# Re-placing score, input product, routing and output steps in a two-layer LSTM kernel

## The chip, the cores and the metric

The kernel runs on one core of a Trainium2 chip. The metric is the device time of one execution in microseconds (us); the median of three runs before the change is 318.37 us (318.31 to 318.74). The engines are TensorE (PE: products, with weight loads as PEld), VectorE (DVE), ScalarE (ACT), GpSimd (POOL) and SyncE (SP: DMA issue). They run their own instruction queues in order and wait for one another by semaphores.

## The reference

Input x has 16 sequences of 128 time steps and 128 features. Two blocks follow each other, each an LSTM with a feed-forward part, each added to its input:

```python
def lstm(x, h0, Wx, Wh, b):              # both layers, hidden size 128
    xW = einsum('ntd,dg->tng', x, Wx) + b
    def step(h, c, xw_t):
        i, f, o, g = split(xw_t + h @ Wh, 4)
        c = sigmoid(f) * c + sigmoid(i) * tanh(g)
        h = sigmoid(o) * tanh(c)
        return h, c
    return scan(step, (h0, 0), xW)

def ffn0(xf):                            # one row per token
    cluster = argmax(calibrate(xf @ cluster_sigs.T))       # of 8
    tile = cluster * 8 + argmax(calibrate(xf @ sigs.T)[that cluster's 8])
    comp = tanh(gelu(xf @ compress_w1 + b1) @ compress_w2 + b2)
    hh = relu(comp @ spline_w1[tile] + spline_b1[tile])
    mag = hh @ spline_w2[tile] + spline_b2[tile]
    y = xf + mag * directions[tile] * output_scale
    return layernorm(y) * gamma + beta

def ffn1(x):
    s = x @ Win + bin                                      # 64 columns
    g = sum_h(relu(s * W1[:, h] + b1[:, h]) * W2[:, h]) + b2   # 16 terms
    return g @ Wout + bout

x = x + ffn0(lstm(x, cond, ...))
x = x + ffn1(lstm(x, cond, ...))
```

`calibrate` is a sigmoid followed by a piecewise linear curve with eight knots. All of it is fp32; the kernel keeps products exact enough by splitting weights into three bf16 parts and h into a high and a low fp16 part.

## The kernel before

**Rounds and halves.** The 128 time steps are cut into 16 chunks of 8 steps. A round has 16 halves: half 2s is step s of layer 0's chunk r, half 2s + 1 a step of layer 1, which runs some two and a half chunks behind (`lstm1_step`). There are 20 rounds, numbered from 0. Rounds 0 and 1 hold layer 0 alone, layer 1 starts in round 2 at half 5, both run to the end of round 15, and layer 1 alone runs to round 18.

**One half.** TensorE makes the state product: 12 products of 16 columns with the high part of h, then 8 with the low part (`h_part`, L560), on top of the input product that already lies in PSUM. ScalarE takes the gate tanh (L824); VectorE mixes (`mixed`, L1059) and updates the cell (`gates<-mixed`, L1066); ScalarE takes the cell tanh (L828); VectorE writes h's high part (L1072) and h itself (L1077); GpSimd subtracts them to get the low part (L444). The next half of the same layer needs both parts. Between them the other layer's half uses the engines.

**Fills.** All other work is put between these steps by hand, at a place for each engine. On TensorE a place is a half: `fill(r, half)` stands behind the state product of that half. On VectorE it is (half, which): 0 stands between mixing and cell update, 1 between cell update and h, 2 and 3 behind h. On ScalarE it is (half, late): 0 stands between gate tanh and cell tanh, 1 behind the cell tanh. A half from 16 on means the next round. An engine's queue is in order, so a fill that waits holds up all that stands behind it.

**Which fills the change touches.** Per chunk of layer 0, one round later: the score product (L581, five bf16 products, 448 columns together), ScalarE's tanh of it (L858), then routing, 15 small steps on VectorE (L1099 to L1148: `away`, `seg`, `gate_v`, `gate_m`, `ranks`, `rank_m` for the cluster, `sel`, `picked`, the same six for the tile, then `one_hot`) and two compression sums (L1082). GpSimd adds `in_cluster` (L463) as soon as the cluster's `rank_m` is there. Layer 0's output x1 (L1200) is turned on TensorE (L704), and four fp32 products of 128 columns per chunk (L537) bring it to layer 1's gates: the input groups, at the halves of `L1_X_AT`. Per chunk of layer 1: eight relus on ScalarE (L836) and eight sums `inner` on VectorE (L1160, L1163), a product with Wout (L648), and the output addition `add_up` (`o_tok`, L1208), after which SyncE stores.

**First rounds.** Two of the four gates' input products of layer 0 are made early, for two chunks at once: 14 fp32 products of 256 columns (`early_part`, L612), each copied out by ScalarE (`keep_early`, L811) before the next may start, at the places of `EARLY_AT` as (round, step). They use the PSUM bank of layer 1 that is opened last (`open_bank(1, 1)`), which waits for all 14.

Of the kernel before, what the change touches and what calls it, by code (L numbers as in the profile page):

```python
# [15 lines left out]
STEPS = 8  # L16
# [26 lines left out]
LAG1 = 2  # L43
EARLY_FROM, EARLY_GATES, GROUP = 2, 2, 2
EARLY_UNITS = (CHUNKS - EARLY_FROM) // GROUP * EARLY_GATES
EARLY_AT = [(0, s) for s in (0, 1, 2, 3, 6, 7)] + [(1, s) for s in (1, 2, 3, 5, 6, 7)] + [(2, 0), (2, 1)]

# [2 lines left out]

FIRST_ROUTE_AT = [(1, 1), (1, 2), (2, 0), (2, 1), (2, 2), (3, 0), (3, 1), (3, 2), (4, 0), (4, 1), (4, 2), (5, 0), (5, 1), (5, 2),
            (6, 0), (6, 1), (7, 1)]
ROUTE_AT = [(0, 1), (0, 2), (1, 0), (1, 1), (2, 0), (2, 1), (2, 2), (3, 0), (3, 1), (4, 0), (4, 1), (4, 2), (5, 0), (6, 0),
            (6, 1), (7, 0), (7, 0)]
SPLINE_AT = [(8, 1), (8, 2), (9, 0), (9, 1), (10, 0), (11, 1), (12, 1)]
AGGREGATE_AT = (10, 2)
INNER_AT = [(10, 1), (12, 2), (13, 1), (14, 2), (15, 1), (21, 1), (22, 2), (23, 1)]
INNER_LATE_AT = INNER_AT[:5] + [(18, 1), (20, 1), (20, 2)]  # L60
INNER_END_AT = [(9, 2), (11, 2), (12, 1), (13, 2), (14, 1), (15, 2), (16, 1), (17, 2)]
OUT_AT, OUT_END_AT = (11, 0), [(6, 2), (4, 1)]

FIRST_X_AT, L0_X_AT = [8, 9, 10, 11], [6, 12]
L1_X_AT = [14, 17, 18, 20]
TURN_H_AT = 5
FFN1_END_AT, FFN1_LAST_END_AT, FFN1_IN_AT, FFN1_IN_END_AT = 10, [6, 4], [8, 9], [7, 8]
TURN_TILE_AT, GATHER_AT, TURN_X1_AT, OUT_BIAS_AT, SCORE_BIAS_AT = 7, 8, 13, 3, 15

FIRST_TANHS_AT, TANHS_AT, GELU_AT, S1_AT, S1_END_AT = (1, 0), (0, 0), (2, 1), (9, 0), (7, 1)  # L70
H_TOK_AT, TILE_T_AT, SPLINE_ROW_AT, X1_T_AT = (6, 1), (7, 0), (8, 0), (13, 0)
RELU_END_AT = [(8, 0), (9, 1), (10, 0), (11, 1), (12, 0), (13, 1), (14, 0), (15, 1)]
RELU_AT = [(10, 0), (11, 0), (12, 0), (14, 0), (15, 0), (17, 0), (18, 0), (19, 0)]

BIAS0_AT, BIAS1_AT = [(4, 0), (5, 0)], [(6, 0), (8, 1)]
LAST = CHUNKS - 1
# [11 lines left out]
def steps_at(places, half, which):  # L88
    return [n for n, place in enumerate(places) if place == (half, which)]
# [59 lines left out]
def build(nc, io, out):  # L149
    with ExitStack() as ctx:  # L150
# [368 lines left out]
        def _(pe):  # L519
# [4 lines left out]
            def open_bank(l, p):  # L524

                for q in range(4):
                    opened = pe.matmul(pre[l][p][:, q].rearrange("d s b -> d (s b)"), ones3[:, :], ones3[:, :], start=(q == 0),
                                       stop=(q == 3), skip_group_check=True)
                opened.then_inc(bank_open, 1)
# [47 lines left out]
            def score(c, part):  # L577

                for wp in range(3 - part):
                    at = slice(SCORES if wp == 2 else 0, SCORES + CH)  # L580
                    mm = pe.matmul(ps_a[:, at], h_part_of(0, c.parity, part), score_wb[:, wp, at], start=False, stop=(part == 1),  # L581
                                   skip_group_check=True)
                return mm
# [32 lines left out]
            def fill(r, half):  # L616
                p = r.parity
                c0, cx, c1, c2 = r - 1, r - 2, r - 3, r - 4
                prepare = r.n < CHUNKS - 1
                if (r.n, half) == (2, 4):  # L620
                    pe.wait_ge(x_pre_ready, EARLY_UNITS)
                    open_bank(1, 1)
                if half == 0 and c0.real:

                    if c0.first:
                        pe.wait_ge(score_w_ready, 1)
                    for part in range(2):
                        if not r.real:
                            pe.wait_ge(part_ready[0][part], c0.count(STEPS, STEPS))
                        scored = score(c0, part)  # L630
                    scored.then_inc(scores_ready, 1)
                for c, at, bank in ((c0, half, 1 - p), (cx, half + 2 * STEPS, p)):

                    if c.real and at in L1_X_AT:
                        q = L1_X_AT.index(at)
                        if q == 0:
# [68 lines left out]
                if half == SCORE_BIAS_AT and r.real:  # L705
# [5 lines left out]
                    if c2.real:  # L711
                        pe.wait_ge(o_ready, c2.count(1, 1))
                    pe.matmul(ps_a[:, 0:SCORES + CH], ones3[:, :], biasb[:, 0:SCORES + CH], start=True, stop=False,
                              skip_group_check=True)
                if half % 2 == 0 and (r.n, half // 2) in EARLY_AT:
                    early_part(EARLY_AT.index((r.n, half // 2)))

# [46 lines left out]
        def _(act):  # L764
# [42 lines left out]
            def keep_early(unit):  # L807

                m, q = unit // EARLY_GATES, unit % EARLY_GATES
                act.wait_ge(x_pre_ps_ready, unit + 1)  # L810
                nc.scalar.activation(x_pre[:, GROUP * m:GROUP * (m + 1), q],  # L811
                                     pre[1][1][:, 0:GROUP].rearrange("d q s b -> d q (s b)"), ACT.Identity,
                                     bias=bias_q[:, 0, q:q + 1]).then_inc(x_pre_ready, 1)
# [25 lines left out]
            def fill(r, half, late):  # L839

                p, here = r.parity, (half, late)
                c0, c1, c2 = r - 1, r - 3, r - 4
                if r.k is None and r.n < 2 and late:
                    prepare_lstm1(2 * STEPS * r.n + half)
                if half % 2 == 1 and not late and (r.n, half // 2) in EARLY_AT:
                    keep_early(EARLY_AT.index((r.n, half // 2)))
                if here in (FIRST_BIAS_AT if r.first else BIAS0_AT) and r.n < CHUNKS - 1:
                    if here == BIAS0_AT[0] and r.n + 1 >= EARLY_FROM:
                        set_early(r - -1)
                    else:  # L850
                        set_bias(0, 1 - p, (FIRST_BIAS_AT if r.first else BIAS0_AT).index(here))
                if here in BIAS1_AT and c0.real:
                    set_bias(1, 1 - p, BIAS1_AT.index(here))
                if here == (FIRST_TANHS_AT if r.n <= 2 else TANHS_AT) and c0.real:
                    if c0.first:
                        act.wait_ge(temp_ready, 1)
                    act.wait_ge(scores_ready, c0.count(1, 1))
                    nc.scalar.activation(tanhs[:, :], ps_a[:, 0:SCORES], ACT.Tanh, scale=half_inv_temp[:, :]).then_inc(tanhs_ready, 1)  # L858
                if here == GELU_AT and c0.real:
                    if not c0.first:  # L860
                        act.wait_ge(comp_summed, c0.count(2))
                    nc.scalar.activation(gelu[:, 0:CH], ps_a[:, SCORES:SCORES + CH], ACT.Gelu).then_inc(gelu_ready, 1)
                if here == H_TOK_AT and c0.real:
                    act.wait_ge(h_tok_ps_ready, c0.count(1, 1))
                    nc.scalar.activation(h_tok[:, :], h_tok_ps, ACT.Identity).then_inc(h_tok_ready, 1)
                if here == TILE_T_AT and c0.real:
                    act.wait_ge(one_hot_ps_ready, c0.count(1, 1))
                    nc.scalar.activation(one_hot_t[:, :], turn_ps, ACT.Identity).then_inc(one_hot_t_ready, 1)  # L868
                if here == SPLINE_ROW_AT and c0.real:
                    act.wait_ge(comp_summed, c0.count(2, 2))  # L870
                    nc.scalar.activation(comp[:, :], comp_sum[:, :], ACT.Tanh).then_inc(comp_ready, 1)
                    act.wait_ge(gathered, c0.count(1, 1))
                    nc.scalar.activation(spline[:, :], ps_c[:, 0:C_DIR], ACT.Identity).then_inc(spline_ready, 1)
                if here == X1_T_AT and c0.real:
                    act.wait_ge(x1t_ps_ready, c0.count(1, 1))
                    nc.scalar.activation(x1_t[:, :], turn_ps, ACT.Identity).then_inc(x1t_ready, 1)  # L876
                if here == (S1_END_AT if c1.n == LAST - 1 else S1_AT) and c1.real and c1.n < LAST:
                    act.wait_ge(s1_ps_ready, c1.count(1, 1))
                    nc.scalar.activation(s1[:, :], ps_d[:, 0:TOK], ACT.Identity, bias=bin2[:, :]).then_inc(s1_ready, 1)
                for c, at in ((c1, half), (c2, half + 2 * STEPS)):  # L880
                    places = RELU_END_AT if c.n == LAST - 1 else RELU_AT
                    if c.real and c.n < LAST and (at, late) in places:
                        relu(c, places.index((at, late)))
# [26 lines left out]
        def _(dve):  # L910
# [339 lines left out]
            def fill(r, half, which):  # L1250

                c0, c1, c2 = r - 1, r - 3, r - 4
                for c, at in ((c1, half), (c2, half + 2 * STEPS)):
                    for j in steps_at(INNER_END_AT if c.n == LAST - 1 else INNER_LATE_AT if c.n == LAST - 2 else INNER_AT, at, which):
                        if c.real and c.n < LAST:
# [16 lines left out]
                if c0.real:  # L1272
                    for n in steps_at(FIRST_ROUTE_AT if r.n <= 2 else ROUTE_AT, half, which):
                        if n <= ONE_HOT:
# [63 lines left out]
```

## Time and profile before

| | us or share |
|---|---|
| median of 3 runs | 318.37 (318.31 to 318.74) |
| profiled execution | 318.42 |
| its span, first to last instruction | 316.6 |
| TensorE busy (PE) | 286.6, 91% of the span |
| VectorE busy (DVE) | 260.4, 82% |
| ScalarE busy (ACT) | 208.7, 66% |
| GpSimd busy (POOL) | 92.9, 29% |
| chain that ended last, by engine | PE 57%, DVE 30%, ACT 7%, issue 4% |
| mean granted TensorE clock | 0.573 of full speed, 0.5 from slice 7 of 40 on |

Busy shares are means over stages with different limits, and matmuls are pipelined with modelled ends, so 91% for PE does not say that TensorE is the bound everywhere. The chain of waits is followed back from the last instruction; its largest lines are the state product (L560, 34%), the input product (L537, 14%), and then VectorE's steps of the cell. A timeline row gives the start, the length, the engine and line, the operation with output and inputs, the shape and the count; brackets at its end say how long the engine stood idle before it and what ended that. DMA moves 18 GB/s on the mean and is at work in the first slices above all.

### The profile page before, as it was taken

To read this page: it belongs to the slowest core of one execution; us is meant where nothing else is said; L and a number is where in the kernel's file an instruction comes from. 1 tells how busy PE (TensorE), PEld (TensorE's weight loads), DVE (VectorE), ACT (ScalarE), POOL (GpSimd) and SP (SyncE) were. 2 spreads that over 40 slices of the span, in tenths; PEclk is the share of its full clock that TensorE was granted. 3 is DMA by queue.
4 is the path that set the end of the run, shared out by engine and by line. 5 is a ranking of instruction groups with operands and counts; after the bars stand their busy time and mean duration, and the time that the engine had idled before them with its cause. 6 is when DMAs were issued, how large, how long until landed. Compare 5 with 4: busy or idle time off the path is not lost.

```text
span 316.6 us, 14769 instructions
## 1 busy us (share of the span) xinstructions
PE 286.6 (91%) x5730; PEld 252.3 (80%) x5730; DVE 260.4 (82%) x1681; ACT 208.7 (66%) x857; POOL 92.9 (29%) x374
## 2 busy tenths in 40 slices
PE   5998898999999999999999999999999999866644
PEld 5566677889898998989999999999999998755533
DVE  3677688788989898998989898989898989875575
ACT  4545455577777777777777777777777776655551
POOL 3323344232322223232323232323232322212242
PEclk9999995555555555555555555555555555555555
DMA  4550000000000000000000000000000000000000
GB/s 137 151 162 15 2 2 3 2 4 3 3 13 2 11 4 11 4 12 3 11 4 11 2 11 5 11 2 12 4 3 14 2 11 4 11 1 10 10 2 18
DMA packets 7841, 5.62 MB, mean 18 GB/s; under 512 B 3416, under 2 KB 6747, under 8 KB 7771
## 3 DMA queue, kind: packets, MB, share of 16 engines
q1 hardware_dynamic: 7451, 4.40, 5.1%
q8 instruction: 45, 0.74, 1.0%
q10 hardware_dynamic: 320, 0.27, 0.3%
q14 instruction: 25, 0.20, 0.2%
HBM read 3.62 MB, written 1.05 MB: 15 GB/s over the span
## 4 chain that ended last, share of the span: by engine, by line
PE 57%; DVE 30%; ACT 7%; issue 4%; DMA 1%; POOL 0%; DVEq 0%; ACTq 0%
PE pre L560 34%; PE pre L537 14%; DVE h_high L1072 5%; DVE mixed L1059 5%; DVE gates L1066 4%; DVE inner L1163 3%; ACT gates L824 3%; ACT cell_tanh L828 3%; DVE h_now L1077 2%; PE ps_b L704 2%; PE pre L612 2%; PE ps_a L581 2%; DVE one_hot L1148 1%; DVE inner L1160 1%; DVE y L1184 1%
## 5 line engine op out<-in xcount | busy, mean ns | idle before, releaser
L560 PEld LDWEIGHTS pre<-h_high,whb 128*128 128x128 bf16 x3048 | 112.9, 107 | 48.3 <-DVE h_high L1072 37.7
L560 PE MATMUL pre<-h_high,whb 128*128 128x16 f16 x3048 | 127.0, 177 | 21.1 <-DVE h_high L1072 20.1
L444 POOL TENSOR_TENSOR h_low<-h_now,h_high 128x16 f16<-128x16 f32 x256 | 58.4, 228 | 212.2 <-DVE h_now L1077 210.7
L560 PE MATMUL pre<-h_low,whb 128*128 128x16 f16 x2032 | 95.2, 176 | 0.1
L828 ACT ACTIVATE cell_tanh<-gates 128x16 f32<-128x16 f32 x256 | 55.4, 216 | 50.5 <-DVE gates L1066 40.4
L824 ACT ACTIVATE gates<-pre 128x64 f32<-128x64 f32 x256 | 56.7, 221 | 38.6 <-PE pre L560 35.1
L560 PEld LDWEIGHTS pre<-h_low,whb 128*128 128x128 bf16 x2032 | 73.9, 105 | 1.1 <-POOL h_low L444 0.2
L537 PE MATMUL pre<-x_t,wx 128*128 128x128 f32 x192 | 71.9, 482 | 0.4 <-ACT x_t L876 0.4
L1059 DVE SCALAR_TENSOR_TENSOR mixed<-gates 128x48 f32<-128x48 f32 x256 | 53.7, 210 | 20.8 <-ACT gates L824 18.6
L1072 DVE TENSOR_TENSOR h_high<-mixed,cell_tanh 128x16 f16<-128x16 f32 x256 | 45.3, 177 | 21.7 <-ACT cell_tanh L828 14.3
L836 ACT ACTIVATE relus<-s,kb,kw 128x128 f32<-128x128 f32 x120 | 57.6, 483 | 0.0
L537 PEld LDWEIGHTS pre<-x_t,wx 128*128 128x128 f32 x192 | 47.2, 307 | 0.8 <-ACT x_t L876 0.7
L1066 DVE SCALAR_TENSOR_TENSOR gates<-mixed 128x16 f32<-128x16 f32 x256 | 44.5, 174 | 3.8
L1077 DVE TENSOR_TENSOR h_now<-mixed,cell_tanh 128x16 f32<-128x16 f32 x256 | 43.4, 170 | 0.0
L1163 DVE SCALAR_TENSOR_TENSOR inner<-relus,kw,inner 128x128 f32<-128x128 f32 x105 | 36.4, 347 | 0.2
L804 ACT ACTIVATE pre<-bias_q 128x256 f32<-128x256 f32 x48 | 18.1, 377 | 0.0
L612 PE MATMUL pre<-x_t,wx 128*128 128x256 f32 x28 | 15.1, 641 | 0.0
L648 PE MATMUL ps_a<-wout,inner 128*128 128x128 f32 x26 | 10.0, 490 | 0.0
L471 POOL TENSOR_TENSOR rstd<-var_eps,minus_half 128x1 f32<-128x1 f32 x16 | 9.3, 581 | 1.3
L599 PE MATMUL ps_c<-tableb,one_hot_t 128*128 128x193 bf16 x32 | 7.8, 346 | 0.6 <-ACT one_hot_t L868 0.6
L811 ACT ACTIVATE x_pre<-pre,bias_q 128x256 f32<-128x256 f32 x14 | 6.6, 471 | 2.2 <-PE pre L612 1.5
L593 PE MATMUL ps_d<-h_high,win2b 128*128 128x128 f16 x45 | 7.9, 313 | 0.0
(182 smaller groups left out, 311.1 us busy)
## 6 DMA issues: line engine op xcount, KB each, us to landing
x_beta<-in_x_tokens SPq DMA_DIRECT2D x4, 256.0 KB, 4.1
x_t<-in_x_turned SPq DMA_DIRECT2D x5, 192.0 KB, 3.6
out_x<-o_tok SPq DMA_DIRECT2D x15, 64.0 KB
wh<-in_L_cond_Wh SPq DMA_DIRECT2D x2, 256.0 KB, 3.1
wx<-in_L_cond_Wx ACTq DMA_DIRECT2D x1, 256.0 KB, 3.3
wx<-in_L_cond_Wx SPq DMA_DIRECT2D x1, 256.0 KB, 3.5
x_t<-in_x_turned SPq DMA_DIRECT2D x1, 64.0 KB, 3.1
beta<-in_L_ffn_norm_beta SPq DMA_DIRECT2D x1, 64.0 KB, 3.2
```

Of the source, the lines that this page charges most:

```text
L444: nc.gpsimd.tensor_tensor(h_low[l][p][:, now], h_now[l][:, :], h_high[l][p][:, now], ALU.subtract).then_inc(part_ready[l][1], 1)
L537: pe.matmul(bank, wx[l][:, g * D:(g + 1) * D], src, start=False, stop=False, skip_group_check=True)
L560: mm = pe.matmul(pre[l][p][:, q, s], whb[l][:, wp, g * D:(g + 1) * D], h_part_of(l, was, part, before), start=False, stop=True, skip_group ...
L612: pe.matmul(pre[1][1][:, 0:GROUP].rearrange("d q s b -> d (q s b)"), wx[0][:, g * D:(g + 1) * D], x_t[:, at].rearrange("d c t -> d (c t)") ...
L824: nc.scalar.activation(gates[l][:, IFO:IFO + 4], pre[l][c.parity][:, :, s], ACT.Tanh).then_inc(gates_ready[l], 1)
L828: nc.scalar.activation(cell_tanh[l][:, :], gates[l][:, CELL], ACT.Tanh, scale=0.5).then_inc(tanh_ready[l], 1)
L836: nc.scalar.activation(relus[:, j, :], s1[:, :], ACT.Relu, bias=kb1[:, j:j + 1], scale=kw1[:, j:j + 1]).then_inc(relus_ready, 1)
L1059: nc.vector.scalar_tensor_tensor(out=mixed[l][:, :], in0=gates[l][:, IFO:IFO + 3], scalar=1.0, in1=gates[l][:, OPEN:CELL + 1:4], op0=ALU.a ...
L1066: nc.vector.scalar_tensor_tensor(out=gates[l][:, CELL], in0=mixed[l][:, 2], scalar=0.5, in1=mixed[l][:, 1], op0=ALU.mult, op1=ALU.add).the ...
L1072: nc.vector.tensor_tensor(h_high[l][c.parity][:, s * B:(s + 1) * B], mixed[l][:, 0], cell_tanh[l][:, :], ALU.mult).then_inc(part_ready[l][ ...
L1077: nc.vector.tensor_tensor(h_now[l][:, :], mixed[l][:, 0], cell_tanh[l][:, :], ALU.mult).then_inc(h_ready[l], 1)
L1163: nc.vector.scalar_tensor_tensor(out=inner[:, :], in0=relus[:, j, :], scalar=kw2[:, j:j + 1], in1=inner[:, :], op0=ALU.mult, op1=ALU.add). ...
```

## The change

It edits tables of places, and three lines of code that read them.

```diff
-EARLY_AT = [(0, s) for s in (0, 1, 2, 3, 6, 7)] + [(1, s) for s in (1, 2, 3, 5, 6, 7)] + [(2, 0), (2, 1)]
+EARLY_AT = [(0, s) for s in (0, 1, 2, 3, 6, 7)] + [(1, s) for s in range(1, STEPS)] + [(2, 0)]
...
-ROUTE_AT = [(0, 1), (0, 2), (1, 0), (1, 1), (2, 0), (2, 1), (2, 2), (3, 0), (3, 1), (4, 0), (4, 1), (4, 2), (5, 0), (6, 0),
+ROUTE_AT = [(1, 1), (2, 0), (2, 1), (2, 1), (2, 2), (3, 0), (3, 1), (4, 0), (4, 1), (4, 2), (5, 0), (5, 1), (5, 1), (6, 0),
             (6, 1), (7, 0), (7, 0)]
...
-INNER_AT = [(10, 1), (12, 2), (13, 1), (14, 2), (15, 1), (21, 1), (22, 2), (23, 1)]
+INNER_AT = [(10, 1), (12, 2), (14, 1), (14, 2), (15, 1), (16, 1), (22, 2), (23, 1)]
-OUT_AT, OUT_END_AT = (11, 0), [(6, 2), (4, 1)]
+OUT_AT, OUT_END_AT = (13, 1), [(6, 2), (4, 1)]
-L1_X_AT = [14, 17, 18, 20]
+L1_X_AT = [14, 16, 18, 20]
...
-TURN_TILE_AT, GATHER_AT, TURN_X1_AT, OUT_BIAS_AT, SCORE_BIAS_AT = 7, 8, 13, 3, 15
-
-FIRST_TANHS_AT, TANHS_AT, GELU_AT, S1_AT, S1_END_AT = (1, 0), (0, 0), (2, 1), (9, 0), (7, 1)
+TURN_TILE_AT, GATHER_AT, TURN_X1_AT, OUT_BIAS_AT, SCORE_AT, SCORE_BIAS_AT = 7, 8, 13, 3, 1, 15
+
+TANHS_AT, GELU_AT, S1_AT, S1_END_AT = (1, 0), (2, 1), (9, 0), (7, 1)
-RELU_AT = [(10, 0), (11, 0), (12, 0), (14, 0), (15, 0), (17, 0), (18, 0), (19, 0)]
+RELU_AT = [(10, 0), (11, 0), (12, 0), (14, 0), (15, 0), (16, 0), (18, 0), (19, 0)]
...
-                if (r.n, half) == (2, 4):
+                if (r.n, half) == (2, 2):
                     pe.wait_ge(x_pre_ready, EARLY_UNITS)
                     open_bank(1, 1)
-                if half == 0 and c0.real:
+                if half == SCORE_AT and c0.real:
...
-                if here == (FIRST_TANHS_AT if r.n <= 2 else TANHS_AT) and c0.real:
+                if here == TANHS_AT and c0.real:
```

Rounds 1 and 2 keep their own routing table, and the tanh of the scores had its new place there already.

TensorE, halves 0 and 1 of round 3: what is moved, as a difference (- before, + now). `pre` is the gates' PSUM, the number behind a name the parity of the buffer, not the layer.

```order
 L560 MATMUL pre_1<-h_low_0,whb 128x16 x8
+L537 MATMUL pre_1<-x_t,wx 128x128
+L560 MATMUL pre_0<-h_high_0,whb 128x16 x12
+L560 MATMUL pre_0<-h_low_0,whb 128x16 x8
 L581 MATMUL ps_a<-score_wb,h_high_0 128x104 x2
 L581 MATMUL ps_a<-score_wb,h_high_0 128x32
 L581 MATMUL ps_a<-score_wb,h_low_0 128x104 x2
-L560 MATMUL pre_0<-h_high_0,whb 128x16 x12
-L560 MATMUL pre_0<-h_low_0,whb 128x16 x8
-L537 MATMUL pre_1<-x_t,wx 128x128
```

The input product now stands ahead of layer 1's state product of half 1, the score behind it. Behind these rows comes the state product of half 2, and behind that half 2's own input product, in both kernels.

VectorE, half 2 of a steady round before (layer 0):

```order
L1059 SCALAR_TENSOR_TENSOR mixed<-gates 128x48
L1114 SCALAR_TENSOR_TENSOR ranks<-gate_v,gate_m,rank 128x8
L1066 SCALAR_TENSOR_TENSOR gates<-mixed 128x16
L1117 TENSOR_REDUCE rank_m<-ranks 128x1
L1072 TENSOR_TENSOR h_high_1<-mixed,cell_tanh 128x16
L1077 TENSOR_TENSOR h_now<-mixed,cell_tanh 128x16
L1131 SCALAR_TENSOR_TENSOR sel<-rank,rank_m,tanhs 128x8x8
```

and the same half now:

```order
L1059 SCALAR_TENSOR_TENSOR mixed<-gates 128x48
L1102 SCALAR_TENSOR_TENSOR seg<-away,bends 128x56
L1066 SCALAR_TENSOR_TENSOR gates<-mixed 128x16
L1105 TENSOR_REDUCE gate_v<-seg 128x8
L1112 TENSOR_REDUCE gate_m<-gate_v 128x1
L1072 TENSOR_TENSOR h_high_1<-mixed,cell_tanh 128x16
L1077 TENSOR_TENSOR h_now<-mixed,cell_tanh 128x16
L1114 SCALAR_TENSOR_TENSOR ranks<-gate_v,gate_m,rank 128x8
```

Routing stands two steps further back, and two steps that depend on each other now lie between the cell update and h; half 5 has such a pair too (`gate_m` and `ranks` of the tile).

VectorE, half 11 before (layer 1), with the output addition between mixing and cell update:

```order
L1059 SCALAR_TENSOR_TENSOR mixed<-gates 128x48
L1208 TENSOR_TENSOR o_tok<-ps_a,x_tok 128x128
L1066 SCALAR_TENSOR_TENSOR gates<-mixed 128x16
L1193 SCALAR_TENSOR_TENSOR centred<-y,mean_var,gamma 128x128
L1072 TENSOR_TENSOR h_high_0<-mixed,cell_tanh 128x16
```

and half 13 now, where it stands between cell update and h:

```order
L1059 SCALAR_TENSOR_TENSOR mixed<-gates 128x48
L1066 SCALAR_TENSOR_TENSOR gates<-mixed 128x16
L1208 TENSOR_TENSOR o_tok<-ps_a,x_tok 128x128
L1072 TENSOR_TENSOR h_high_0<-mixed,cell_tanh 128x16
L1077 TENSOR_TENSOR h_now<-mixed,cell_tanh 128x16
```

The inner sum that stood there has moved on to half 14's gap, and the one of half 5 to half 0's.

## Rows read from the trace of the kernel before

**Rows 1.** Timeline, ScalarE, round 11: gate tanhs (start us, us, engine, operation).

```profile
190.58 0.22 ACT L824 ACTIVATE gates<-pre 128x64 f32<-128x64 f32 x1
...
191.71 0.22 ACT L824 ACTIVATE gates<-pre 128x64 f32<-128x64 f32 x1 [0.20 <-PE pre L560]
...
192.86 0.22 ACT L824 ACTIVATE gates<-pre 128x64 f32<-128x64 f32 x1 [0.22 <-PE pre L560]
...
194.86 0.23 ACT L824 ACTIVATE gates<-pre 128x64 f32<-128x64 f32 x1
...
203.11 0.21 ACT L824 ACTIVATE gates<-pre 128x64 f32<-128x64 f32 x1
...
207.25 0.22 ACT L824 ACTIVATE gates<-pre 128x64 f32<-128x64 f32 x1
```

**Rows 2.** Timeline, TensorE, halves 0 to 2 of round 11.

```profile
190.40 0.36 PE L581 MATMUL ps_a<-score_wb,h_high 128*128 128x104 bf16 x3
190.60 0.34 PE L581 MATMUL ps_a<-score_wb,h_low 128*128 128x104 bf16 x2
190.91 0.49 PE L560 MATMUL pre<-h_high,whb 128*128 128x16 f16 x12
...
191.53 0.77 PE L537 MATMUL pre<-x_t,wx 128*128 128x128 f32 x2
192.09 0.51 PE L560 MATMUL pre<-h_high,whb 128*128 128x16 f16 x12
...
192.67 0.78 PE L537 MATMUL pre<-x_t,wx 128*128 128x128 f32 x2
```

**Rows 3.** Timeline, VectorE, halves 0 to 2 of round 11.

```profile
190.67 0.18 DVE L1072 TENSOR_TENSOR h_high<-mixed,cell_tanh 128x16 f16<-128x16 f32 x1
...
191.54 0.18 DVE L1072 TENSOR_TENSOR h_high<-mixed,cell_tanh 128x16 f16<-128x16 f32 x1
...
192.09 0.20 DVE L1105 TENSOR_REDUCE gate_v<-seg 128x8 f32<-128x56 f32 x1
192.21 0.17 DVE L1066 SCALAR_TENSOR_TENSOR gates<-mixed 128x16 f32<-128x16 f32 x1
192.33 0.16 DVE L1112 TENSOR_REDUCE gate_m<-gate_v 128x1 f32<-128x8 f32 x1
192.67 0.17 DVE L1072 TENSOR_TENSOR h_high<-mixed,cell_tanh 128x16 f16<-128x16 f32 x1 [0.18 <-ACT cell_tanh L828]
...
193.11 0.21 DVE L1059 SCALAR_TENSOR_TENSOR mixed<-gates 128x48 f32<-128x48 f32 x1 [0.19 <-ACT gates L824]
193.24 0.22 DVE L1114 SCALAR_TENSOR_TENSOR ranks<-gate_v,gate_m,rank 128x8 f32<-128x8 f32 x1
```

**Rows 4.** Timeline, VectorE and TensorE, halves 11 to 13 of round 11.

```profile
202.60 0.28 DVE L1208 TENSOR_TENSOR o_tok<-ps_a,x_tok 128x128 f32<-128x128 f32 x1
...
203.42 0.20 DVE L1059 SCALAR_TENSOR_TENSOR mixed<-gates 128x48 f32<-128x48 f32 x1
...
203.77 0.35 DVE L1200 SCALAR_TENSOR_TENSOR x_tok<-centred,rstd,x_beta 128x128 f32<-128x128 f32 x1
...
204.18 0.47 PE L704 MATMUL ps_b<-ident,x_tok 128*128 128x128 f32 x1
```

**Rows 5.** Timeline, TensorE, step 4 of round 1.

```profile
32.20 0.48 PE L599 MATMUL ps_c<-tableb,one_hot_t 128*128 128x193 bf16 x2 [0.20 <-ACT one_hot_t L868]
33.36 0.49 PE L560 MATMUL pre<-h_high,whb 128*128 128x16 f16 x12 [0.68 <-DVE h_high L1072]
```

**Rows 6.** Timeline, GpSimd and VectorE, in round 2 and in round 11.

```profile
47.01 0.52 POOL L480 TENSOR_TENSOR x_beta<-x_beta,beta 128x128 f32<-128x128 f32 x1
47.13 0.43 DVE L1066 SCALAR_TENSOR_TENSOR gates<-mixed 128x16 f32<-128x16 f32 x1
...
195.51 0.21 DVE L1105 TENSOR_REDUCE gate_v<-seg 128x8 f32<-128x56 f32 x1
195.54 0.34 POOL L463 TENSOR_SCALAR in_cluster<-rank,rank_m 128x16 f32<-128x16 f32 x1
```

## The prediction

> **What bounds the kernel now.** I read the chain of waits on the page first: more than half of it is TensorE's products on the previous state, and behind them VectorE's steps of the cell. That says two recurrences share TensorE, not which of the two things, the length of one recurrence's chain or TensorE's queue, ends last in which half. So I went to the timeline of one steady round, round 11, engine by engine, and measured each half from the start of its gate tanh to the start of the next.
>
> Round 11 runs from 190.58 to 207.25, 16.67 us, or 2.08 per pair of halves [rows 1]. The reader is to see two kinds of pair. Layer 0's step from half 2 to half 4 takes 194.86 - 192.86 = 2.00, the shortest that I found while both layers run. The step from half 0 to half 2 takes 192.86 - 190.58 = 2.28 [rows 1, 3]. Its cell work is short (gate tanh 190.58 to the end of h, 191.54 + 0.18 = 191.72, 1.14), and layer 0's next state product starts at 192.09, 0.37 behind that h, where a product that only waits for its h starts 0.06 behind it (190.91 behind 190.85): the pair is long by TensorE's queue [rows 1 to 3]. There the queue shows why: after the score of half 0 TensorE starts the next state product at 190.91 only because h of the half before ends at 190.67 + 0.18 = 190.85; then, in halves 1 and 2, it runs two fp32 input products without a pause, 0.56 each (191.53 to 192.09) plus 0.58 for the state product behind (192.09 to 192.67) [rows 2, 3]. One half has a wait, and the next two have none: the work is there, but in the wrong order.
>
> **The exchange of score and input product.** Nothing is added; the input product moves in front of layer 1's state product of half 1, the score behind it. I take over the start of the fill at 190.40 [rows 2].
> - Half 0 now: 190.40 + 0.56 = 190.96. The wait for h (190.85) is covered, with about 0.05 paid instead. State product 0.58: 191.54, against 191.53 before. Nothing gained or lost.
> - Half 1 now: the score. Its first three products, 240 columns, take 190.60 - 190.40 = 0.20, so its 448 columns take 0.37. 191.54 + 0.37 = 191.91, later than h of half 0 (191.72), so TensorE still doesn't wait. State product 0.58: 192.49.
> - Half 2's input product starts at 192.49 instead of 192.67: 0.18 earlier [rows 2]. From there layer 0's chain (2.00) and all that follows is the same work 0.18 earlier, since no row in the steady rounds hangs on a DMA.
>
> The score was never timed with a full queue behind it: at most it takes 190.91 - 190.40 = 0.51, which includes the wait, and that would leave 0.04; with a state product 0.03 shorter, as behind bf16 work, the gain is 0.21. I take 0.18, from the nearest rows. Below zero only the chain could take it, which is the slow rival below. It applies where both layers run and a score is there: rounds 3 to 15, 13 rounds: 13 x 0.18 = 2.34.
>
> On ScalarE the tanh of the scores moves with them by one half, and one relu takes its place. The half that had the tanh had a chain of 1.14, the one with the relu 191.71 to 192.67 + 0.17, 1.13 [rows 1, 3]: swapped, the same.
>
> **Routing's places.** Fourteen small VectorE steps start one half later and end where they did, so two gaps between cell update and h now hold two dependent steps: half 2 (sum and maximum) and half 5 (maximum and ranks). The gap: cell update at 192.21, the step behind it at 192.33 (+0.12), h at 192.67 (+0.46) [rows 3]. Two steps in half 2: the sum from +0.12, its successor 0.24 later as at 192.09 and 192.33, so +0.36, ending at +0.52; h may start 0.08 before an earlier step's end (192.21 against 192.09 + 0.20): +0.44, just inside +0.46. In half 5: +0.12 + 0.16 + 0.04 = +0.32, the ranks' 0.22 to +0.54, minus 0.08: +0.46, nothing to spare [rows 3]. I cost both at nothing; hidden by the cell tanh. If the cover fails, 0.16 + 0.04 = 0.20 each. Halves 3 and 4 get one step each of a length that halves 1 to 5 had before: nothing. The inner sum that leaves half 5 goes into the gap of half 0, which held a score step, and its relu is issued in that half too, ahead of the cell tanh, as in half 1 before: nothing.
>
> **The output addition.** In half 11 it stands between mixing and cell update (0.28 at 202.60), so h and all behind it come late: half 12's mixing starts 203.42 - 203.11 = 0.31 after its gate tanh, where 193.11 - 192.86 = 0.25 is usual [rows 1, 3, 4]. Half 12's late steps end in x1, at 203.77 + 0.35 = 204.12, and TensorE's turn of x1 starts at 204.18 [rows 4]: 0.06 behind it, the lag that a product has behind the h it waited for (190.91 behind 190.85), so the turn waits for x1. The next layer-0 step stands behind that turn. So 0.05 per round comes back, in rounds 4 to 15: 12 x 0.05 = 0.60; bounds 0 and 0.06. In its new gap, half 13, it replaces an inner sum and is shorter: nothing. The store leaves two halves later and nothing waits for it before the end.
>
> **The early product and the opened bank.** One fp32 product of 256 columns now also runs in step 4 of round 1, behind the gather at 32.20 [rows 5]. TensorE idles 0.68 there until h at 33.36. Gather until 32.20 + 0.48 = 32.68 at most; the product has twice the columns of the input product of 0.56 [rows 2], so 1.12 at most: 33.80. That is between 0 and 0.44 late; but the gather's 0.48 holds its drain (the score's first three show 0.36 for 0.20 of queue, rows 2), and the idle time takes most of the rest: I take 0.1. Opening the fourth bank moves from a half that starts layer 1 to one with a free queue; what it frees is followed by VectorE's queue and I count 0, up to 0.2 gained.
>
> **Sum.** Against the profiled execution's own 318.42 (span 316.6 and 1.8 around it; the median is 318.37): -2.34 - 0.60 + 0.10 = -2.84, 315.6. A steady round falls from 16.67 to 16.44.
>
> **Rivals.**
> - The score fills its slot: at 0.51 the exchange gives 0.04, so 318.42 - 13 x 0.04 - 0.60 + 0.10 = 317.4. For: half 0 has no row that separates it from the wait. Against: 240 columns in 0.20.
> - GpSimd's in_cluster holds VectorE up. In half 4 it runs from 195.54 for 0.34, and the new step in that gap, with two inputs from SBUF, belongs where the sum of 195.51 stands now [rows 6]. Which starts first is decided by 0.03 us. If GpSimd does, the step starts at 195.88 and takes 0.22; h could start at 196.10 - 0.08 = 196.02 instead of 195.86, 0.16 late: 13 x 0.16 = 2.1, 317.7, about no change. For: at 47.13 a cell update took 0.43 where 0.17 is usual, under GpSimd's 0.52 addition [rows 3, 6]. Against: that addition had 128 columns, this one 16. The Trainium skill (SBUF — State Buffer, section "SBUF: two separate sides") says that VectorE with two SBUF inputs and GpSimd lock a shared port pair, the first for its whole instruction; the row at 47.13 agrees for the large addition, and no row here shows it for in_cluster.
> - Slower: the two full gaps overrun. Both have 0.00 to 0.02 to spare by my sum; if each dependent step costs a little more, the second stands before h and h comes 0.20 late, in layer 0 (half 2) and in layer 1 (half 5); TensorE's queue is in order, so each layer's delay is passed to the other: 13 x 0.40 = 5.2, and 315.6 + 5.2 = 320.8. It decides from the point where a pair ends more than 0.54 after the cell update starts.
>
> **How the numbers follow.** The measurement can tell about 0.2%, 0.64 us, from no change: faster is below 317.73, slower above 319.01. The forecast gets 0.70 (its own range 315.0, from 0.21 and 0.06, to 316.6, from 0.13 with 0.02 and the 0.44 of step 4), the filled slot 0.10 (faster), GpSimd 0.10 (at the edge, counted as the same), the overrun 0.10 (slower). Faster 0.80, same 0.10, slower 0.10. The range 314.8 to 317.8 holds the first three and leaves out the overrun.
>
> **What would show it.** Right: in round 11 half 0 to half 2 falls from 2.28 to about 2.10, two input products no longer stand in neighbouring halves, the wait of 0.05 to 0.1 ahead of half 1's state product is gone, and half 12's mixing follows its gate tanh by 0.25. Gate tanh to the end of h stays near 1.14 in halves 2 and 5. Wrong: h of halves 2, 4 or 5 later than 1.2 after the gate tanh, a score of more than 0.45, or steady rounds that are as long as before while halves 0 to 2 are shorter.

## The result and the profile after

The median is 314.71 us (314.24 to 315.23, five runs) against 318.37 of the kernel before in the same comparison (317.96 to 318.74): ratio 0.9886, 95% interval 0.9872 to 0.9899. That is 3.66 us less where 2.8 less was forecast, and 0.09 us below the lower end of the forecast's range. The profiled execution took 314.93, inside the range and 3.49 less than the profiled execution before. The starts of the gate tanhs (first of all, first of round 3, first of round 16) split these 3.49: 0.14 comes from the start, 0.57 is lost in rounds 0 to 2 (57.77 - 7.36 = 50.41 against 57.34 - 7.50 = 49.84), 3.85 is gained in rounds 3 to 15 (271.54 - 57.77 against 274.96 - 57.34), and 0.07 behind them. So the steady rounds gave a third more than forecast (3.85 against 2.94), and the first rounds took 0.57 instead of 0.10.

The page's head, of the kernel after:

```profile
span 313.1 us, 14769 instructions
...
PE 284.5 (91%) x5730; PEld 255.1 (81%) x5730; DVE 263.5 (84%) x1681; ACT 209.1 (67%) x857; POOL 95.4 (30%) x374
...
PE 57%; DVE 31%; ACT 7%; issue 4%; POOL 1%; POOLq 0%; DVEq 0%; ACTq 0%
```

Busy shares and the chain by engine hardly move (TensorE 91% and 57% in both); a change of order inside a round doesn't show there. The timeline of round 11 does. ScalarE's gate tanhs, the answer to [rows 1] (halves 0, 1, 2 and 4, and half 0 of round 12):

```profile
188.69 0.22 ACT L824 ACTIVATE gates<-pre 128x64 f32<-128x64 f32 x1
...
189.84 0.22 ACT L824 ACTIVATE gates<-pre 128x64 f32<-128x64 f32 x1 [0.22 <-PE pre L560]
...
190.75 0.22 ACT L824 ACTIVATE gates<-pre 128x64 f32<-128x64 f32 x1
...
192.75 0.22 ACT L824 ACTIVATE gates<-pre 128x64 f32<-128x64 f32 x1
...
205.07 0.22 ACT L824 ACTIVATE gates<-pre 128x64 f32<-128x64 f32 x1
```

The round takes 205.07 - 188.69 = 16.38 instead of 16.67. Half 0 to half 2 is 2.06 instead of 2.28 (on the mean over rounds 3 to 13 it is 0.21 less); half 2 to half 4 is 2.00, as before. TensorE in the same halves, the answer to [rows 2]:

```profile
188.51 0.78 PE L537 MATMUL pre<-x_t,wx 128*128 128x128 f32 x2
189.08 0.51 PE L560 MATMUL pre<-h_high,whb 128*128 128x16 f16 x12
...
189.66 0.36 PE L581 MATMUL ps_a<-score_wb,h_high 128*128 128x104 bf16 x3
189.85 0.34 PE L581 MATMUL ps_a<-score_wb,h_low 128*128 128x104 bf16 x2
189.99 0.51 PE L560 MATMUL pre<-h_high,whb 128*128 128x16 f16 x12
...
190.56 0.77 PE L537 MATMUL pre<-x_t,wx 128*128 128x128 f32 x2
```

Now nothing waits: 0.57 for the input product, 0.58 for the state product, 0.33 for the score (189.66 to 189.99), 0.57 for the next state product, 2.05 in all, where 190.40 to 192.67 was 2.27. The forecast had 2.09. The difference is the score: 0.33, not 0.37. I had scaled 240 columns in 0.20 to 448 in 0.37; here the first three take 0.19 (189.66 to 189.85) and the last two, 208 columns, only 0.14. [rows 2] could not tell it, as the state product behind the score waits there. The trace of the kernel before holds a sign of it: its fifth score product starts 0.04 behind the fourth, which starts at 190.60, where 104 columns by my scaling take 0.09.

```profile
190.64 0.29 PE L581 MATMUL ps_a<-score_wb,h_low 128*128 128x104 bf16 x1
```

VectorE in halves 2 and 4 and GpSimd beside half 4, which answer to [rows 3, 6]:

```profile
191.26 0.18 DVE L1066 SCALAR_TENSOR_TENSOR gates<-mixed 128x16 f32<-128x16 f32 x1
191.37 0.21 DVE L1105 TENSOR_REDUCE gate_v<-seg 128x8 f32<-128x56 f32 x1
191.62 0.16 DVE L1112 TENSOR_REDUCE gate_m<-gate_v 128x1 f32<-128x8 f32 x1
191.72 0.17 DVE L1072 TENSOR_TENSOR h_high<-mixed,cell_tanh 128x16 f16<-128x16 f32 x1
...
193.38 0.38 POOL L463 TENSOR_SCALAR in_cluster<-rank,rank_m 128x16 f32<-128x16 f32 x1
193.39 0.24 DVE L1099 SCALAR_TENSOR_TENSOR away<-picked,kpos 128x56 f32<-128x56 f32 x1
...
193.72 0.17 DVE L1072 TENSOR_TENSOR h_high<-mixed,cell_tanh 128x16 f16<-128x16 f32 x1
```

In half 2 the second step ends 191.62 + 0.16 - 191.26 = 0.52 behind the start of the cell update and h starts at +0.46: both as the forecast had them. In half 4 h ends 193.72 + 0.17 - 192.75 = 1.14 behind the gate tanh; before it was 195.86 + 0.18 - 194.86 = 1.18 (that h is shown with the routing run below). Over rounds 3 to 13 the halves 3 to 5 take 2.87 together where they took 2.90, and my sum did not have these 0.03. Not all of it belongs to the edit: runs 2, 3 and 6 below keep routing's old places, and their profiled executions take 2.89 there. So 0.02 to 0.03.

VectorE and TensorE in halves 11 and 12, with ScalarE's gate tanh of half 12, which answer to [rows 4]:

```profile
200.57 0.17 DVE L1066 SCALAR_TENSOR_TENSOR gates<-mixed 128x16 f32<-128x16 f32 x1
...
200.95 0.22 ACT L824 ACTIVATE gates<-pre 128x64 f32<-128x64 f32 x1
...
201.21 0.21 DVE L1059 SCALAR_TENSOR_TENSOR mixed<-gates 128x48 f32<-128x48 f32 x1
...
201.57 0.34 DVE L1200 SCALAR_TENSOR_TENSOR x_tok<-centred,rstd,x_beta 128x128 f32<-128x128 f32 x1
...
201.97 0.48 PE L704 MATMUL ps_b<-ident,x_tok 128*128 128x128 f32 x1
```

The mixing of half 12 follows its gate tanh by 201.21 - 200.95 = 0.26 instead of 0.31, and the turn of x1 still starts 0.06 behind x1 (201.57 + 0.34 = 201.91). Over rounds 4 to 13 the halves 11 to 13 take 2.98 together where they took 3.04: 0.06 per round, the upper bound of the term that the forecast took as 0.05.

### The profile page after: what moved, and what is told of

It is laid out like the page before. It is cut to its first block, busy times and chain, and to the rows that moved or that the text cites. A ratio compares the mean times of both kernels' runs of the same rounds, so it can differ in the third digit from the quotient of the medians.

```text
span 313.1 us, 14769 instructions
## 1 busy us (share of the span) xinstructions
PE 284.5 (91%) x5730; PEld 255.1 (81%) x5730; DVE 263.5 (84%) x1681; ACT 209.1 (67%) x857; POOL 95.4 (30%) x374
## 4 chain that ended last, share of the span: by engine, by line
PE 57%; DVE 31%; ACT 7%; issue 4%; POOL 1%; POOLq 0%; DVEq 0%; ACTq 0%
PE pre L560 32%; PE pre L537 14%; DVE mixed L1059 6%; DVE h_high L1072 5%; DVE gates L1066 4%; PE pre L612 3%; ACT gates L824 3%; ACT cell_tanh L828 2%; DVE h_now L1077 2%; DVE inner L1163 2%; PE ps_b L704 2%; PE ps_a L581 2%; DVE one_hot L1148 1%; DVE inner L1160 1%; DVE y L1184 1%
## 5 line engine op out<-in xcount | busy, mean ns | idle before, releaser
L537 PE MATMUL pre<-x_t,wx 128*128 128x128 f32 x192 | 73.1, 486 | 0.4 <-ACT x_t L876 0.4
L612 PE MATMUL pre<-x_t,wx 128*128 128x256 f32 x28 | 16.2, 683 | 0.1
L471 POOL TENSOR_TENSOR rstd<-var_eps,minus_half 128x1 f32<-128x1 f32 x16 | 10.5, 659 | 1.3
L480 POOL TENSOR_TENSOR x_beta<-x_beta,beta 128x128 f32<-128x128 f32 x16 | 7.9, 495 | 0.0
```

Of the source, the lines that this page charges most:

```text
L537: pe.matmul(bank, wx[l][:, g * D:(g + 1) * D], src, start=False, stop=False, skip_group_check=True)
L612: pe.matmul(pre[1][1][:, 0:GROUP].rearrange("d q s b -> d (q s b)"), wx[0][:, g * D:(g + 1) * D], x_t[:, at].rearrange("d c t -> d (c t)") ...
```

## The experiments

Eleven runs in three groups, each group beside the kernel before on the same chip. Its median there was 318.38 in the first group, 318.31 in the second, 318.84 in the third, so what follows speaks of differences within a group. The theory after the result was: in the steady rounds the score is shorter than I had taken it and routing's new places give a little of their own; in the first rounds the early products cost half a microsecond. Runs 3 and 4 refuted the last point; from then on the theory was that what is lost there is TensorE's pace in that execution. The rivals: the score fills its slot and the gain is elsewhere; the parts gain only together.

**1. The exchange with what has to move for it** (output addition and first rounds as before):

```diff
-L1_X_AT = [14, 17, 18, 20]
+L1_X_AT = [14, 16, 18, 20]
+SCORE_AT = 1
-TANHS_AT = (0, 0)
+TANHS_AT = (1, 0)
+ROUTE_AT = [(1, 1), (2, 0), (2, 1), (2, 1), (2, 2), ...]
 OUT_AT = (11, 0)
```

> The exchange with all that has to move for it (score in half 1, input product in half 0, tanh of the scores, routing's places, one relu, one inner sum); the output addition stays in half 11 and the first rounds are those of the kernel before. Theory (the score takes 0.33 us in a full queue and the new routing places give 0.03 more per round): half 0 to half 2 falls from 2.27 to 2.05, halves 3 to 5 together by 0.03, 13 x 0.24 = 3.1, 315.2 us, and round 3 starts where it did before. Rival A (my forecast's 0.18 and nothing else, the rest of the gain is from the first rounds or the output addition): 316.0. Rival B (the two parts gain only together, as the output's delay eats part of the exchange's gain): 316.5 or more.

Measured: 315.67 (314.97 to 315.70), ratio 0.9914 (0.9901 to 0.9927), 2.71 less. A steady round is 16.40 against 16.65, 13 x 0.25 = 3.2 where the theory had 3.1; but rounds 0 to 2 took 50.38 in this execution, half a microsecond more than the profiled one before, with the early products' table of before (the score stands in half 1 there too). So the steady part came as the theory said, and round 3 did not start where it did before; the first rounds are the question of runs 6 and 8.

**2. The output addition alone.**

```diff
-INNER_AT = [(10, 1), (12, 2), (13, 1), (14, 2), ...
+INNER_AT = [(10, 1), (12, 2), (14, 1), (14, 2), ...
-OUT_AT, OUT_END_AT = (11, 0), [(6, 2), (4, 1)]
+OUT_AT, OUT_END_AT = (13, 1), [(6, 2), (4, 1)]
```

> Only the output addition moves from half 11 to the gap of half 13, with the inner sum that it displaces. Theory: h of half 11 comes 0.08 earlier and the halves 11 to 13 together lose 0.05 to 0.06 per round in rounds 4 to 15: 318.37 - 12 x 0.055 = 317.7 us. Rival (in the order of before, the full queue of halves 1 and 2 takes it back): 318.3.

Measured: 317.46, ratio 0.9979 (0.9970 to 0.9987), which is 0.41 to 0.96 less (the medians are 0.92 apart). The round goes from 16.65 to 16.57. The step holds alone, and the two parts add up: by the ratios 2.74 + 0.67 = 3.4, against 3.6 for the whole change, whose interval alone is wider than the difference. The rival that they gain only together falls.

**3. The early products and the opened bank alone.**

```diff
-EARLY_AT = ... [(1, s) for s in (1, 2, 3, 5, 6, 7)] + [(2, 0), (2, 1)]
+EARLY_AT = ... [(1, s) for s in range(1, STEPS)] + [(2, 0)]
-                if (r.n, half) == (2, 4):
+                if (r.n, half) == (2, 2):
```

> Only the early products and the opened bank are changed, the steady rounds are those of before. Theory (the early products of the first rounds cost what the changed kernel's first rounds are longer by, 57.77 - 7.36 against 57.34 - 7.50, 0.57 us): 318.9 us, with the extra time in step 7 of round 1 and step 0 of round 2. Rival A (the cost was that execution's TensorE clock, which rose later, and not the new places): within 0.2 of 318.4. Rival B (the queue of round 2, where the score now stands behind the early product): no extra time here, since the score is in half 0 ahead of it, 318.2.

Measured: 317.90, ratio 0.9989 (0.9980 to 0.9997): 0.1 to 0.6 faster, not slower. My theory for this run fell. Rival B's 318.2 lies in that interval, rival A's "within 0.2 of 318.4" only touches it. Its rounds 0 to 2 took 56.91 - 7.32 = 49.59, the least of all the profiled executions.

**4. The change without that part.**

```diff
-EARLY_AT = ... [(1, s) for s in range(1, STEPS)] + [(2, 0)]
+EARLY_AT = ... [(1, s) for s in (1, 2, 3, 5, 6, 7)] + [(2, 0), (2, 1)]
-                if (r.n, half) == (2, 2):
+                if (r.n, half) == (2, 4):
```

> The changed kernel with the first rounds' early products and the opened bank put back as before. Theory (they cost 0.4 to 0.6 in the changed kernel): 314.2 us, with round 3 starting at 57.3 instead of 57.8. Rival (it is where the score stands in round 2, or the clock of that execution): 314.7, round 3 still starts at 57.7.

Measured: 314.42 (313.97 to 314.75), ratio 0.9879 (0.9866 to 0.9892), 3.96 less than before. The time is what the theory said, and yet round 3 starts at 57.68, which is what the rival said: the first rounds are as long without the early product. With run 3 it speaks against a fixed cost of half a microsecond for the early products; runs 10 and 11 repeat it side by side.

**5. Routing's new places alone**, with score and input product in the order of before:

```diff
-L1_X_AT = [14, 16, 18, 20]
+L1_X_AT = [14, 17, 18, 20]
-SCORE_AT = 1
+SCORE_AT = 0
```

(against run 1.)

> The kernel before with only routing's new places (with the tanh of the scores one half later, one relu and one inner sum that give way); score and input product stand in the order of before. Theory: halves 3 to 5 get 0.03 shorter as in the changed kernel and halves 0 and 1 stay at 1.12 and 1.15: 13 x 0.03 = 0.4, 318.0 us. Rival A (that gain hangs on the exchange): 318.4. Rival B (the full gaps of halves 2 and 5 overrun by 0.20 each): 323.6.

Measured: 317.98, ratio 0.9988 (0.9979 to 0.9998), 0.06 to 0.67 less. Its gate tanhs of halves 3 and 6 in round 11, and then VectorE of the kernel before in half 4:

```profile
193.98 0.22 ACT L824 ACTIVATE gates<-pre 128x64 f32<-128x64 f32 x1
...
196.84 0.22 ACT L824 ACTIVATE gates<-pre 128x64 f32<-128x64 f32 x1
```

```profile
195.39 0.19 DVE L1066 SCALAR_TENSOR_TENSOR gates<-mixed 128x16 f32<-128x16 f32 x1
...
195.86 0.18 DVE L1072 TENSOR_TENSOR h_high<-mixed,cell_tanh 128x16 f16<-128x16 f32 x1
```

Half 3 to half 6 takes 196.84 - 193.98 = 2.86, on the mean over rounds 3 to 13 2.87, against 2.90 in the kernel before. Halves 0 to 2 are untouched (1.12, 1.15 and 1.15). The second fence is the half 4 of before: h at 195.86, 0.47 behind the cell update. Beside the 2.89 of runs 2, 3 and 6, which have routing's old places too, it is 0.02. So the places alone give 0.02 to 0.03 in these halves, 0.3 to 0.4 us over 13 rounds; which of the moved steps gives it, or whether the relu and the inner sum that give way do, no run separates.

**6. The score twice, in the order of before.**

```diff
                         scored = score(c0, part)
+                        if 3 <= r.n <= 15:
+                            scored = score(c0, part)
```

> The kernel before with the five score products run twice in rounds 3 to 15 (the scores come out doubled). Theory (five of them take 0.33 in a full queue, and half 0 has a wait of some 0.18 ahead of the state product): the second set ends at 190.40 + 0.66 = 191.06 where the state product started at 190.91, so 0.12 to 0.15 per round, 13 x 0.135 = 1.8, 320.1 us. Rival (the score fills its slot of 0.51): 13 x 0.51 = 6.6, 325.0 us.

Measured: 320.25 (320.18 to 320.67), ratio 1.0063 (1.0049 to 1.0077), 1.94 more. TensorE in half 0 of its round 11:

```profile
192.06 0.56 PE L581 MATMUL ps_a<-score_wb,h_high 128*128 128x104 bf16 x6
192.46 0.51 PE L581 MATMUL ps_a<-score_wb,h_low 128*128 128x104 bf16 x4
192.77 0.51 PE L560 MATMUL pre<-h_high,whb 128*128 128x16 f16 x12
...
193.34 0.78 PE L537 MATMUL pre<-x_t,wx 128*128 128x128 f32 x2
```

Two scores take 0.71, where one and its wait took 190.91 - 190.40 = 0.51 [rows 2]; the round gets 0.14 longer (16.79). The slot of 0.51 was 0.33 of work and 0.18 of wait. And the state product behind takes 0.57 (192.77 to 193.34) where it took 0.62 with h late (190.91 to 191.53). In the kernel before, GpSimd's low part of h came late as well:

```profile
191.02 0.22 POOL L444 TENSOR_TENSOR h_low<-h_now,h_high 128x16 f16<-128x16 f32 x1 [0.91 <-DVE h_now L1077]
```

It ended at 191.24, and the eight low products started at 191.29, 0.38 behind the high ones, and took 0.24. In this run they start 0.36 behind (193.13) and take 0.21. So the wait for h seems to bring a second, short one for its low part. The rival of the filled slot, 325, is out.

This run's instructions in rounds 0 to 2 are those of the kernel before, one for one, and still the time to round 3's first gate tanh was 57.94 - 7.36 = 50.58 against 49.84. The fp32 products of 256 columns show why. Pairs of them in the kernel before, then in this run:

```profile
36.61 1.06 PE L612 MATMUL pre<-x_t,wx 128*128 128x256 f32 x2
...
40.51 0.67 PE L612 MATMUL pre<-x_t,wx 128*128 128x256 f32 x2
...
42.57 0.60 PE L612 MATMUL pre<-x_t,wx 128*128 128x256 f32 x2
```

```profile
36.44 1.06 PE L612 MATMUL pre<-x_t,wx 128*128 128x256 f32 x2
...
40.69 1.18 PE L612 MATMUL pre<-x_t,wx 128*128 128x256 f32 x2
...
43.24 1.06 PE L612 MATMUL pre<-x_t,wx 128*128 128x256 f32 x2
```

The same pair takes 1.06 or 0.60. Run 5's execution shows what these two are: there the granted clock is 0.50 from 36.45 to 37.50 us, over a pair of 1.06, and 1.00 from 42.98 to 43.58, over a pair of 0.60. That is the lower and the higher of TensorE's two levels (1.2 and 2.4 GHz). By these durations the kernel before had the higher pace from about 40 us on, this run only behind the pair at 43.24. In the changed kernel's profiled execution the pair at 40.97 took 1.06 too. So the 0.57 that it lost in rounds 0 to 2 is within the 0.74 by which one and the same stream of instructions varies.

**7. The score twice in the changed kernel** (the same edit).

> The changed kernel with the five score products run twice in rounds 3 to 15 (the scores come out doubled). Theory (queue full in half 1, five products take 0.33): 13 x 0.33 = 4.3, 319.0 us. Rival (half 1 still has a wait that covers part of the score): 13 x 0.2 = 2.6, 317.3 us. With my forecast's 0.37 for the score it would be 319.5.

Measured: 319.11 (318.97 to 319.59), ratio 1.0028 (1.0018 to 1.0037). TensorE in its half 1:

```profile
192.53 0.56 PE L581 MATMUL ps_a<-score_wb,h_high 128*128 128x104 bf16 x6
192.93 0.51 PE L581 MATMUL ps_a<-score_wb,h_low 128*128 128x104 bf16 x4
193.23 0.51 PE L560 MATMUL pre<-h_high,whb 128*128 128x16 f16 x12
```

Two sets take 0.70, the round goes from 16.34 to 16.71, all 0.37 of the second set are paid: no wait is left in half 1, and the rival's 317.3 is out. A second set costs 0.37, what the forecast had taken for the first, and the first costs 0.33. By the rounds this run should be 13 x 0.37 = 4.8 above the changed kernel; the profiled executions are 4.65 apart, the medians, from two groups, 4.4.

**8. A third dependent step in the gap of half 2.**

```diff
-ROUTE_AT = [(1, 1), (2, 0), (2, 1), (2, 1), (2, 2), ...
+ROUTE_AT = [(1, 1), (2, 0), (2, 1), (2, 1), (2, 1), ...
```

> The changed kernel with a third dependent routing step (ranks of the cluster) in the gap of half 2, from behind h. Theory (the gap takes two and no more: the third starts 0.035 behind the second and takes 0.22, h starts 0.08 before its end): gate tanh to the end of h in half 2 rises from 1.155 to 1.38, and all of it is paid: 13 x 0.22 = 2.9, 317.6 us. Rival (half 2 has slack in TensorE's queue that takes most of it): under 1.0, below 315.7 us.

Measured: 317.75 (316.96 to 317.99), ratio 0.9981 (0.9972 to 0.9990): 3.0 slower than the changed kernel. VectorE in its half 2:

```profile
193.18 0.19 DVE L1066 SCALAR_TENSOR_TENSOR gates<-mixed 128x16 f32<-128x16 f32 x1
193.30 0.21 DVE L1105 TENSOR_REDUCE gate_v<-seg 128x8 f32<-128x56 f32 x1
193.55 0.16 DVE L1112 TENSOR_REDUCE gate_m<-gate_v 128x1 f32<-128x8 f32 x1
193.74 0.23 DVE L1114 SCALAR_TENSOR_TENSOR ranks<-gate_v,gate_m,rank 128x8 f32<-128x8 f32 x1
193.89 0.17 DVE L1072 TENSOR_TENSOR h_high<-mixed,cell_tanh 128x16 f16<-128x16 f32 x1
```

h starts 193.89 - 193.18 = 0.71 behind the cell update instead of 0.46, and the round gets 0.23 longer. The slow rival's mechanism is real and paid in full; with two steps its point was not reached, as the forecast's sum of the gap said.

This run also bears on the first rounds. There it has the changed kernel's instructions, its pairs of 256 columns take 1.06 or more throughout, and rounds 0 to 2 take 57.90 - 7.31 = 50.59, beside 50.58 of run 6 with the order of before, which had a little of the higher pace. So at the lower pace these two executions show no cost of the change.

**9. One compression sum moved from half 7 to half 4** (on run 4's kernel):

```diff
-             (6, 1), (7, 0), (7, 0)]
+             (6, 1), (4, 1), (7, 0)]
```

> The changed kernel without its early-product part, and one of the two compression sums that stand ahead of half 7's cell update goes to the gap of half 4, behind away. The sum takes 0.18 there, ends some 0.73 - 0.39 = 0.34 behind the cell update's start plus 0.12, and h of half 4 starts where it did. Theory (half 7's chain of 1.26 is what half 8's gate tanh, held behind half 7's cell tanh in ScalarE's queue, and half 9 wait for): gate tanh to the end of h in half 7 falls to 1.15, the halves 7 and 8 together lose 0.06 to 0.10, 13 x 0.08 = 1.0: 313.4 us. Rival A (TensorE's queue of half 6 to 8 holds it, gather and first-layer products): unchanged, 314.4. Rival B (the gap of half 4 overruns): 0.1 per round slower, 315.7.

Measured: 314.98 (314.22 to 316.12), ratio 0.9884 (0.9863 to 0.9905), not to be told from run 10's 315.01. The trace shows the step: half 7's gate tanh to the end of h falls from 1.26 to 1.15, a round to 16.30 from 16.35, half of what I expected, and the 313.4 of the theory did not come. 13 x 0.05 = 0.65 is below what five runs with this spread can show, so it stays open whether it is a gain.

**10 and 11. The changed kernel again, and run 4's again, side by side.**

> The changed kernel once more, beside the next one on the same chip. Theory (what differs in rounds 0 to 2 between executions is when TensorE's products go at their double pace for some microseconds, not the early products): 314.7 us, and not to be told from the next kernel, less than 0.2 apart. Rival (the new places of the early products cost what the profiled execution's first rounds were longer by): 0.4 us or more above it.

> The changed kernel with the early products and the opened bank of before, once more, beside the kernel above. Theory: within 0.2 us of it, 314.5. Rival: 0.4 or more below it, 314.2.

Measured: 315.01 (314.38 to 315.34; ratio 0.9880, 0.9862 to 0.9897) with the early product's new places, 315.15 (315.06 to 315.55; ratio 0.9888, 0.9873 to 0.9903) without. That is 0.14 apart, the other way than the first comparison and run 4 had it. The early products' part is worth less than these runs can tell, and no version here is shown to beat the changed kernel. The pairs of 256 columns of the changed kernel in this second execution:

```profile
34.12 0.70 PE L612 MATMUL pre<-x_t,wx 128*128 128x256 f32 x2
...
36.31 0.60 PE L612 MATMUL pre<-x_t,wx 128*128 128x256 f32 x2
...
38.52 0.60 PE L612 MATMUL pre<-x_t,wx 128*128 128x256 f32 x2
...
40.76 1.06 PE L612 MATMUL pre<-x_t,wx 128*128 128x256 f32 x2
```

Here the higher pace came at 34 us and was gone at 40.8, and round 1 took 16.62 instead of 16.97.

## Why the prediction was right or wrong

- **What bounds the kernel.** Right: half 0 to half 2 was long by TensorE's queue, by a wait in one half and none in the next two. Run 1 alone gives most of the gain.
- **The exchange, 0.18 per round.** The mechanism was right, the term was too small: 0.21 on the mean over rounds 3 to 13, so 13 x 0.03 = 0.4 us more. The step that failed is the score's 0.37, scaled by columns from its first three products; it measured 0.33 (run 7 shows that a second set costs 0.37). With it the wait was mis-sized: 0.18 ahead of half 1's state product (run 6), not 0.05 to 0.1. The forecast's upper bound of 0.21 was met by luck: it stood on the same 0.37 with 0.03 off the state product, which came out 0.57 and not 0.55.
- **Routing's places, costed at nothing.** The second step that failed: they gave 0.02 to 0.03 per round in halves 3 to 5, 0.3 to 0.4 us in all, by the trace and by run 5. I asked of the moved steps only what they would cost in their new gaps and not what their old ones would gain by being freed. Both full gaps fit as worked out, half 2 to the hundredth; in half 5 h starts at 0.46 as well (194.86 - 194.40).
- **The output addition, 0.05 per round.** Right: 0.06, run 2.
- **The early product, +0.1.** In step 4 of round 1 it cost 0.02. TensorE there, the answer to [rows 5]:

```profile
32.08 0.48 PE L599 MATMUL ps_c<-tableb,one_hot_t 128*128 128x193 bf16 x2 [0.20 <-ACT one_hot_t L868]
32.35 1.11 PE L612 MATMUL pre<-x_t,wx 128*128 128x256 f32 x2
33.26 0.52 PE L560 MATMUL pre<-h_high,whb 128*128 128x16 f16 x12
```

  The state product follows the gather by 1.18, before by 33.36 - 32.20 = 1.16: the idle time held it. What the first rounds lost in the profiled execution, 0.57, fits their pace (runs 6, 8 and 10), which no part of the sum named; it hid part of what the two terms above were short by: the steady rounds missed the sum by 3.85 - 2.94 = 0.91, the whole by 3.49 - 2.84 = 0.65.
- **The rivals.** The filled slot is refuted by run 6. The overrun did not come, and run 8 shows its price. GpSimd's in_cluster started 0.01 ahead of the VectorE step with two inputs from SBUF (193.38 and 193.39), the order under which I had it block the step by 0.16; the step took 0.24 and h was on time. Rounds 3 to 13 all show it so, with GpSimd ahead by 0.01 or nothing. The Trainium skill (SBUF — State Buffer, section "SBUF: two separate sides") has the one that starts first hold the shared port pair for its whole instruction; by that the step would have begun at 193.76. The row does not agree for a GpSimd operation of 16 columns, as far as a start 0.01 earlier can be trusted, and the measurement decides.
- **The range.** With both upper bounds, 0.21 and 0.06, the sum gives 315.0; the range went 0.2 lower, to 314.8, without a term for it beside the opened bank's "up to 0.2", which no run shows. The upper end that it gives, 316.6, does not follow from 0.13, 0.02 and 0.44; these give 316.9. The range held neither a gain from routing nor a shorter score, and the median came out 0.09 below it. With the measured terms it would have been 318.42 - 13 x (0.21 + 0.03) - 12 x 0.06 = 314.58, and 315.15 with the 0.57 of the first rounds; less the 0.14 and 0.07 at the start and the end that is 314.94, beside the profiled 314.93. That the profiled execution fell inside the range is owed to the 0.57.

## What to carry to other kernels

Where two recurrences share an engine with a queue in order, compare each half's queue with its neighbours': one half with a wait beside two without is a gain to be had by order alone, worth the wait (here 0.18) and what hangs on it. Work that stands in front of a wait is best timed product by product; scaled by columns the score came out 0.04 too long and the wait as much too short. When moved work is costed, work out what the places that it leaves gain as well as what the new ones lose, or the range is open on one side. And before a small difference in a stage is put down to an edit, compare the stage in other executions with the same instructions there: here the first rounds differ by 0.74 us, and halves 3 to 5 by 0.01 per round.

## What the runs showed of the hardware

- TensorE's pace in the first 50 us differs between executions with the same instructions: 1.06 or 0.60 for the same pair of fp32 products, at different places, and 49.84 to 50.58 us for rounds 0 to 2.
- In these traces the granted clock reads 1.00 until its first recorded change, whatever the products do: in the kernel before it reads so at 36.61 us, where the pair took 1.06, while in run 5, where earlier changes are on record, it reads 0.50 over the same pair. So a mean such as the 0.573 of the kernel before counts as full speed a stretch whose products went at the lower pace. In run 8 no change was recorded at all:

```profile
core 0: 316.1 us, clock 1.000
...
193.06 0.51 PE L560 MATMUL pre<-h_high,whb 128*128 128x16 f16 x12
```

  (span and mean granted clock, and a row of its TensorE timeline.) Twelve state products take 0.51 there as in the kernel after at 189.08, where the granted clock reads 0.5. The Trainium skill (TensorE: Matmul & The Clock Gate, section "Seeing it yourself") warns that recorded clock events have been seen to be unreliable on this chip; the trace agrees for the time ahead of the first recorded change, where the duration of a known product was the better witness.
- A set of five score products costs 0.33 behind a state product and 0.37 behind another set, the same 448 columns.
